# A scan kernel whose next group's projection, taps and Silu are issued one chunk earlier, over four chunks instead of three

## The chip, the cores and the metric

One NeuronCore of a Trainium2 chip runs one program. The metric is device time in microseconds (us). The times below are three executions of the kernel before, and one more execution was taken with the hardware profiler; every row of a trace is from that one.

## What is computed

The input is eight sequences of 1,024 tokens, 128 wide. Two layer norms come first, then two branches whose results are added to the input: a Mamba2 layer and a mixture of eight experts with two experts per token.

```python
xn = layernorm(x)                                   # used by both branches
zxbcdt = layernorm(xn, ln_w, ln_b) @ W_in.T         # z 256, xBC 512, dt 4
conv = conv_b + sum(pad(xBC)[k:k + l] * conv_w[:, k] for k in range(4))
xBC = conv * sigmoid(conv)                          # Silu: x 256, B 128, C 128
# state space scan, 4 heads of 64, in chunks (128 tokens here):
Y_diag = einsum(C, B, L, X);  states = einsum(B, decay_states, X)
Y_off  = einsum(C, states_prev, state_decay_out)    # the state runs from chunk to chunk
y = (Y_diag + Y_off + xs * D) * silu(z)
mamba = xn + rmsnorm(y) @ W_out.T
ffn = sum over the 2 best experts e: weight_e * down_e(silu(gate_e(xn)) * up_e(xn))
out = x + mamba + ffn
```

## The kernel before

The program has a stretch in which inputs are normalised and routed (to about 119 us), the scan (119 to 521 us), the experts (to about 785 us) and the sum of the parts. The change touches the scan alone, and the first slot of four programs.

In the scan a **chunk** is 128 tokens, a **group** four chunks (512 tokens) and a sequence two groups, so there are 64 chunks in 16 groups. The first and the last sequence are written out; the six between are a hardware loop (`over_sequences`). `q` is the number of a chunk within its group, 0 to 3, `nn` its number in all, `g` the half of the sequence.

While the chunks of one group are scanned, the next group is prepared. Its input projection makes six tiles of 128 x 512 in the order B, C, x0, x1, z0, z1 (`ORDER`). For each tile TensorE runs three matmuls into PSUM bank 0 (`project`, L712), ScalarE copies it out (`keep_proj`, L502), and for the first four tiles ScalarE makes the last of the four taps (`tap0`, L509) and VectorE adds the other three (`other_taps`, L999, 12 per group, their places in the chunks given by the table `FILL`). `halo` (L515) copies the three columns that the taps need from the group before. Then ScalarE runs the Silu over the four convolved tiles (`silu`, L523, 2,048 columns in one instruction) and over z (L524). Two tiles are projected in each of the chunks 0, 1 and 2; the Silu stands in chunk 3.

Each engine works in the order in which its program is written, and waits on semaphores. For one chunk j these are the programs:

- TensorE: `exponents(j+1)` (L722, L723), `front(j+1)` (C times B and three transposes, L731 and L733, reads the Silu's result; in chunk 3 it stands at the end), a `project`, `project_out(nn-3)` (L764, L766), `middle(j)` (L745, L748, L749: the products of the chunk and its state), `turn_y(nn-1)` (L756), a `project`.
- VectorE: `outputs(j-1)` (L1091, L1094, L1096: new state and y, from `middle`), `skip` and `gate` of chunk nn-2, `by_token(j+1)` (L1075 xdt, L1077, L1080 m_sb), with taps between them.
- ScalarE: `keep_out(nn-4)` (L563, L564), `decays(nn+1)` (L529, Exp), `row(nn)` (L556, normalised rows for the experts), the projection's copies and taps, `square(nn-2)` (L568).
- GpSimd: `state_k` (L424), small copies, a copy of the row that `row(nn)` wrote (L409), a scatter of it to memory (L414), `inputs_to_end(nn+1)` (L394, which writes xde), a second scatter (L414).

`middle(j)` waits for `outputs(j-1)` and for xde of chunk j. `project_out` waits for the last `keep_out`, since it has one PSUM bank. GpSimd's `inputs_to_end(nn+1)` stands behind the first scatter of chunk nn:

```python
pool.wait_ge(xn_done, nn + 1)           # row(nn) of ScalarE
nc.gpsimd.tensor_copy(rows[:, r, 1, 0:D], rows[:, r, 0, 0:D])
...
scatter(j % R, 0)
inputs_to_end(nn + 1, (j + 1) % 2)      # writes xde of the next chunk
scatter(j % R, 1)
```

Of the kernel before, what the change touches and what calls it, by code (L numbers as in the profile page):

```python
# [27 lines left out]
P = 128  # L28
# [23 lines left out]
ROW = D + 4  # L52
R = 4
TURN0, TURN1 = 2, MP // R
EPS = 1e-5
EXP_FLOOR = -104.0
MASKED = -1.0e30
# [2 lines left out]
def program(nc, x, ln_w, ln_b, w_in_t, w_dt, conv_w, conv_b, dt_bias, a_log, d_skip, rms_w, w_out_t,  # L60
            router, gate_w, up_w, down_w, out):
    ctx = ExitStack()
    with ctx:  # L63
        def sb(name, shape, dt=F32):
            return ctx.enter_context(nc.sbuf_tensor(name, shape, dt))
# [60 lines left out]
        state = sb("state", [P, DI])  # L126
        state_k = sb("state_k", [P, DI])
        small = sb("small", [P, 1432])
        x_hi = sb("x_hi", [P, 2, PS], F32R)
        x_lo = sb("x_lo", [P, 2, PS], F32R)  # L130
        rows = sb("rows", [P, R, K, ROW])
# [129 lines left out]

        @block.sync
        def _(sp):

            for i in range(8):
                sp.dma_start(x_sb[:, 8 * i:8 * i + 8, :], x[:, 8 * i:8 * i + 8, :]).then_inc(ld_x[i], 16)
# [81 lines left out]

        @block.gpsimd
        def _(pool):  # L350
            n = [0]

            def chain(ins):

                n[0] += 1
                ins.then_inc(pool_chain, 1)
                pool.wait_ge(pool_chain, n[0])
# [4 lines left out]
            pool.tensor_copy(rows[:, 0, 0, D:D + 1], tokid[:, 0:1]).then_inc(consts, 1)  # L362
            for t, v in ((ident, 0.0), (upper, 1.0), (strict_b, 1.0), (mask_b, 0.0)):
                chain(pool.memset(t[:, :], v))
            pool.memset(ones[:, :], 1.0)
            chain(pool.memset(ones_b[:, :], 1.0))
            chain(pool.affine_select(out=ident[:, :], in_=ident[:, :], compare_op=ALU.not_equal, fill=1.0, base=0,
# [83 lines left out]

        @block.scalar
        def _(act_e):
            A = nc.scalar.activation
            n = [0]

# [41 lines left out]
            def keep_proj(g6, i, par):  # L498

                act_e.wait_ge(proj_ps, g6 + i + 1)  # L500
                t = ORDER[i]
                A(proj[:, t, HALO:] if t < NCT else group_act(par)[:, t, :], bank[0][:, :], ACT.Identity,  # L502
                  bias=proj_b[:, t:t + 1]).then_inc(proj_done, 1)
# [5 lines left out]
                A(group_act(par)[:, t, :], proj[:, t, HALO:], ACT.Identity, bias=cb_c[:, t:t + 1],  # L509
                  scale=taps[:, t, HALO:]).then_inc(tap0_done, 1)  # L510

            def halo(g, par):

                src = proj[:, :, GT:] if par else xw_hi[:, 0:HALO].bitcast(F32).unsqueeze(1).broadcast_to([P, NCT, HALO])
                A(proj[:, :, 0:HALO], src, ACT.Copy).then_inc(halo_done, 1)  # L515
                act_e.wait_ge(halo_done, g + 1)

            def silu(g, par):
                act_e.wait_ge(taps_done, (g + 1) * NCT * HALO)
                act_e.wait_ge(proj_done, (g + 1) * NAT)  # L520
                conv, gate = (act[:, (par * NAT + t) * GT:(par * NAT + t + n) * GT]
                              for t, n in ((0, NCT), (NCT, NAT - NCT)))
                A(conv, conv, ACT.Silu).then_inc(silu_done, 1)  # L523
                A(gate, gate, ACT.Silu).then_inc(gate_silu, 1)  # L524

            def decays(nn, u):

                act_e.wait_ge(dd_done, nn + 1)
                A(l_sb[:, u, :], bank[2][:, :], ACT.Exp).then_inc(l_done, 1)  # L529


            act_e.wait_ge(e_done, 3)
            halo(0, 0)
            for i in range(NAT):
                keep_proj(0, i, 0)
                if i < NCT:
# [4 lines left out]
            A(tv[4], tv[3], ACT.Exp).then_inc(top2_exp, 1)  # L541
            silu(0, 0)
            decays(0, 0)
            act_e.wait_ge(dp_done, 1)
            A(tv[7], tv[6], ACT.Exp).then_inc(dp_exp, 1)
            act_e.wait_ge(norm_done, 2)
            act_e.wait_ge(st_zero, 16 * 8)
            act_e.wait_ge(slots_done, 1)

            def row(nn, r, uses):  # L550

# [14 lines left out]
            def square(nn, u):  # L566
                act_e.wait_ge(gate_done, nn + 1)
                A(sq[:, u, :], yg[:, u, :], ACT.Square).then_inc(sq_done, 1)  # L568

            def sequence(b):  # L570
                first, last = is_first(b), is_last(b)
                for j in range(SC):
                    nn, q, g = b * SC + j, j % GC, j // GC
                    more = not (last and g == 1)
                    nxt, g6 = b * 2 + g + 1, (b * 2 + g + 1) * NAT
                    if not (first and j < 4):
                        keep_out(nn - 4)
                    if not (last and j == SC - 1):
                        decays(nn + 1, (j + 1) % 2)
                    row(nn, j % R, None if first and j < R else b * 2 + j // R)  # L580
                    if more and q == 0:
                        halo(nxt, 1 - g)
                    if more and q < 3:
                        keep_proj(g6, 2 * q, 1 - g)
                    if more and q == 0:
                        tap0(g6, 0, 1 - g)
                    if more and q == 3:
                        silu(nxt, 1 - g)
                    if not (first and j < 2):
                        square(nn - 2, j % 2)  # L590
                    if more and q == 1:

                        tap0(g6, 2, 1 - g)
                    if more and q < 3:
                        keep_proj(g6, 2 * q + 1, 1 - g)
                    if more and q < 2:
                        tap0(g6, 2 * q + 1, 1 - g)
                    if last and g == 1 and q:
                        weights_high(q - 1)

# [46 lines left out]
        def _(pe):  # L647
# [77 lines left out]

            def front(b, j):

                if j % GC == 0:
                    pe.wait_ge(silu_done, b * 2 + j // GC + 1)
# [48 lines left out]
            mm(bank[5][:, :], ones_b[:, :], ohf, start=True, stop=True).then_inc(rank_ps, 1)  # L778
            exponents(0, 0)
            front(0, 0)  # L780
            pe.wait_ge(slots_done, 1)

            def sequence(b):
                first, last = is_first(b), is_last(b)
                for j in range(SC):
                    nn, q, g = b * SC + j, j % GC, j // GC
                    ahead = not (last and j == SC - 1)
                    more = not (last and g == 1) and q < 3
                    nxt = (b if g == 0 else b + 1), 1 - g, (b * 2 + g + 1) * NAT
                    if ahead:  # L790
                        exponents(b, j + 1)
                    if ahead and q < 3:
                        front(b, j + 1)
                    if more:
                        project(*nxt, 2 * q)
                    if not (first and j < 3):
                        project_out(nn - 3, (j - 3) % 2, first and j < 4)
                    middle(b, j)
                    if not (first and j < 1):
                        turn_y(nn - 1, (j - 1) % 2, first and j < 2)  # L800
                    if more:
                        project(*nxt, 2 * q + 1)
                    if ahead and q == 3:
                        front(b, j + 1)

            over_sequences(pe, sequence)
            project_out(NT - 3, (NT - 3) % 2, False)
# [47 lines left out]

        @block.vector
        def _(dve):
            V = nc.vector
            n = [0]

# [260 lines left out]
            def gate(nn, j, group):  # L1121
                ab, cs, u = group_act(j // GC), in_group(j), j % 2
                dve.wait_ge(skip_done, nn + 1)
                if j % GC == 0:
# [3 lines left out]
                                ALU.mult).then_inc(gate_done, 1)  # L1128


            FILL = (((0, 0), (0, 0), (0, 1), (1, 4)),
                    ((4, 5), (5, 6), (0, 0), (6, 8)),
                    ((8, 9), (9, 10), (10, 11), (11, 12)),
                    ((0, 0),) * 4)

            by_token(0, 0, lambda: None)

            def sequence(b):
                first, last = is_first(b), is_last(b)
                for j in range(SC):  # L1140
                    nn, q, g = b * SC + j, j % GC, j // GC

                    def fill(place):
                        if not (last and g == 1):
# [122 lines left out]
```

## Time and profile before

| | us |
|---|---|
| three runs | 836.32, 837.65, 840.09 (median 837.65) |
| the profiled execution, its own time | 835.0 |
| its span, first to last instruction | 833.0 |
| mean granted TensorE clock over the span | 0.942 |
| scan, about 119 to 521 | 402 |

In the views a row of the timeline is: start us, duration us, engine, line, operation, output and inputs, shapes, count, and in brackets the idle time before it with what ended it. PE is TensorE, DVE VectorE, ACT ScalarE, POOL GpSimd. L numbers are lines of the kernel before.

### The profile page before, as it was taken

What the parts mean: (1) busy time and instruction counts of PE and PEld (TensorE: products, weight loads), DVE (VectorE), ACT (ScalarE), POOL (GpSimd) and SP (SyncE); (2) the same over time, 40 slices, a digit from 0 to 9 for tenths busy, and PEclk for the clock granted to TensorE, in tenths of its full rate; (3) what the DMA queues carried; (4) which work ended last, traced back from release to release, by engine and by line L of the source; (5) the groups of instructions that cost most, each with busy time, mean ns of one, the idle gap of its engine ahead of it and who ended that gap; (6) DMA issues with size and microseconds to landing.
All of it is one profiled execution on the core that took longest, in us unless ns stands there. A gap on an engine that the chain in (4) does not pass through costs nothing. (4 is left out here: it accounts for less than half of the span.)

```text
span 833.0 us, 15618 instructions
## 1 busy us (share of the span) xinstructions
PE 649.0 (78%) x3782; PEld 533.2 (64%) x3783; DVE 593.9 (71%) x1486; ACT 462.6 (56%) x966; POOL 458.6 (55%) x615
## 2 busy tenths in 40 slices
PE   0794538899988998989988988798888889888400
PEld 0694226677666776767767767587777777777400
DVE  7787978988888888879888887455555555555222
ACT  0452537586877687766787774455555555555300
POOL 3000016667777777767777777055555555555543
PEclk9999999999999999989999997899999999999855
DMA  9970100000000000000000023133333333333099
GB/s 305 254 136 0 28 1 24 22 22 25 25 24 20 21 24 24 24 20 24 21 24 24 21 91 112 43 91 94 91 96 92 94 96 90 95 90 92 16 266 338
DMA packets 72135, 62.51 MB, mean 75 GB/s; under 512 B 9545, under 2 KB 65232, under 8 KB 72113
## 3 DMA queue, kind: packets, MB, share of 16 engines
q1 hardware_dynamic: 63408, 45.19, 20.8%
q0 software_dynamic: 8704, 17.06, 5.9%
q8 instruction: 9, 0.15, 0.1%
q14 instruction: 14, 0.11, 0.0%
HBM read 30.73 MB, written 32.54 MB: 76 GB/s over the span
## 5 line engine op out<-in xcount | busy, mean ns | idle before, releaser
L440 POOL DMA_INDIRECT moe_d<-raw,slot_st x144 | 141.7, 984 | 127.7 <-issue 124.6
L414 POOL DMA_INDIRECT slots_d<-rows,slot_st x128 | 144.9, 1132 | 64.5 <-POOL rows L409 32.0
L999 DVE SCALAR_TENSOR_TENSOR act<-raw,taps,act 128x512 f32<-128x512 f32 x192 | 156.3, 821 | 9.5 <-ACT act L509 8.0
L394 POOL TENSOR_TENSOR xde<-xdt,e_end 128x256 f32<-128x256 f32 x64 | 44.9, 701 | 131.7 <-DVE xdt L1075 130.0
L1189 DVE CAST x_hi<-bank 128x256 fp32r<-128x256 f32 x72 | 30.6, 425 | 101.8 <-PE bank L831 88.6
L745 PE MATMUL bank<-xdt,m_sb 128*128 128x64 f32 x512 | 73.5, 289 | 35.0 <-DVE y_sb L1096 25.5
L745 PEld LDWEIGHTS bank<-xdt,m_sb 128*128 128x128 f32 x512 | 65.3, 199 | 39.6 <-DVE y_sb L1096 28.8
L824 PE MATMUL bank<-xw_hi,x_hi 128*128 x144 | 64.0, 444 | 30.2 <-DVE x_lo L1191 30.2
L635 ACT ACTIVATE raw<-bank 128x256 f32<-128x256 f32 x72 | 28.2, 393 | 87.2 <-remote 80.6
L850 PE MATMUL bank<-act,raw 128*128 x576 | 76.1, 275 | 0.2 <-ACT raw L635 0.2
L850 PEld LDWEIGHTS bank<-act,raw 128*128 128x128 f32 x576 | 70.0, 192 | 0.5 <-issue 0.5
L623 ACT ACTIVATE l_sb<-bank 128x256 f32<-128x256 f32 x144 | 47.3, 382 | 36.5 <-PE bank L824 36.4
L1203 DVE SCALAR_TENSOR_TENSOR m_sb<-l_sb,rows,bank 128x256 f32<-128x256 f32 x144 | 62.2, 473 | 1.1 <-issue 1.1
L502 ACT ACTIVATE raw<-bank,proj_b 128x512 f32<-128x512 f32 x64 | 44.1, 689 | 30.9 <-PE bank L712 29.1
L568 ACT ACTIVATE sq<-yg 128x256 f32<-128x256 f32 x64 | 26.3, 410 | 59.6 <-DVE yg L1126 59.4
L1075 DVE TENSOR_TENSOR xdt<-bank,dts 128x256 f32<-128x256 f32 x64 | 26.5, 415 | 46.0 <-PE bank L733 46.0
L824 PE MATMUL bank<-xw_lo,x_hi 128*128 x144 | 57.3, 398 | 0.0
L824 PE MATMUL bank<-xw_hi,x_lo 128*128 x144 | 57.3, 398 | 0.0
L824 PEld LDWEIGHTS bank<-xw_hi,x_hi 128*128 128x128 f32 x144 | 27.3, 190 | 41.9 <-issue 37.4
L509 ACT ACTIVATE act<-raw,cols,taps 128x512 f32<-128x512 f32 x64 | 52.0, 812 | 1.7
L712 PE MATMUL bank<-xw_hi,w_hi 128*128 (+1 forms) x96 | 48.3, 503 | 5.5 <-ACT raw L502 3.2
L424 POOL TENSOR_TENSOR state_k<-state,e_tot 128x256 f32<-128x256 f32 x56 | 38.1, 680 | 20.2 <-DVE state L1094 10.6
(231 smaller groups left out, 1731.8 us busy)
## 6 DMA issues: line engine op xcount, KB each, us to landing
slots_d<-rows SPq DMA_DIRECT2D x8, 1188.0 KB, 14.9
rows<-slots_d SPq DMA_DIRECT2D x72, 132.0 KB
act<-moe_d SPq DMA_DIRECT2D x12, 512.0 KB, 7.4
x_sb<-in_x SPq DMA_DIRECT2D x8, 512.0 KB, 7.2
act<-in_x SPq DMA_DIRECT2D x64, 64.0 KB
out<-x_sb SPq DMA_DIRECT2D x8, 512.0 KB, 7.2
moe_d<-raw,slot_st POOLq DMA_INDIRECT x144
slots_d<-rows,slot_st POOLq DMA_INDIRECT x128
```

Of the source, the lines that this page charges most:

```text
L394: nc.gpsimd.tensor_tensor(by_head(xde[:, u, :]), by_head(xdt[:, u, :]), per_head(e_end, nn), ALU.mult).then_inc(xde_done, 1)
L414: nc.gpsimd.indirect_dma_start(out=slots_d, out_offset=bass.IndirectOffsetOnAxis(ap=slot_st[:, r, c:c + 1], axis=0), in_=rows[:, r, c, :], ...
L440: nc.gpsimd.indirect_dma_start(out=moe_d, out_offset=bass.IndirectOffsetOnAxis(ap=slot_st[:, r, c:c + 1], axis=0), in_=ym[r][:, c * D:(c + ...
L502: A(proj[:, t, HALO:] if t < NCT else group_act(par)[:, t, :], bank[0][:, :], ACT.Identity, bias=proj_b[:, t:t + 1]).then_inc(proj_done, 1)
L509: A(group_act(par)[:, t, :], proj[:, t, HALO:], ACT.Identity, bias=cb_c[:, t:t + 1], scale=taps[:, t, HALO:]).then_inc(tap0_done, 1)
L623: a = A(l_sb[:, r % 2, c * F:(c + 1) * F], bank[2 + 2 * (r % 2) + c][:, 0:F], ACT.Silu)
L712: m = mm(bank[0][:, :], w[:, c], v[:, bass.ds(b * SW + PADW + half * GT, GT)], start=(a == 0), stop=(a == 2))
L745: mm(bank[5][:, h * HD:(h + 1) * HD], m_sb[:, u, h * P:(h + 1) * P], xdt[:, u, h * HD:(h + 1) * HD], start=True, stop=True)
L824: gu = mm(bank[2 + 2 * (r % 2) + c][:, :], xs[:, r % 2, c * P:(c + 1) * P], w[:, bass.ds(ex * (2 * F), 2 * F)], start=(a == 0), stop=(a == 2))
L850: o = mm(bank[1 + 6 * (r % 2)][:, c * D:(c + 1) * D], ht[r % 2][:, (2 * c + f) * P:(2 * c + f + 1) * P], dn_sb[:, bass.ds(ex * (2 * D) + f ...
L999: V.scalar_tensor_tensor(out=group_act(par)[:, t, :], in0=proj[:, t, k:k + GT], scalar=taps[:, t, k:k + 1], in1=group_act(par)[:, t, :], o ...
L1203: h = V.scalar_tensor_tensor(out=m_sb[:, r % 2, c * F:(c + 1) * F], in0=l_sb[:, r % 2, c * F:(c + 1) * F], scalar=rows[:, r, c, D + 1:D + ...
```

## The change

The six tiles of a group are now prepared over four chunks. Tile 0 (B) of the group **after** the next one is projected in chunk 2, copied out and given its first tap there, and VectorE adds its other three taps in chunk 3. Tiles 1 and 2 follow in chunk 0, 3 and 4 in chunk 1, tile 5 in chunk 2. `silu` of the next group moves from chunk 3 to the end of chunk 2 on ScalarE; it is cut into the first 128 columns of each tile and the rest, and a Silu and an Exp of one column are put ahead of and behind it. `front` of the next group's first chunk moves ahead of `middle` in chunk 3. `exponents`, `decays` and `keep_out` that stood in chunk 3 move to the end of chunk 2. Before the loop, tile 0 of the second group is prepared. Each of four programs begins with an instruction that fixes the slot at which it starts in the instruction memory.

```diff
+HEAD = {"act": 123, "dve": 167, "pool": 179, "sp": 0}
@@ sync, gpsimd, scalar, vector: each its own
+            sp.addr_align(256, offset=HEAD["sp"], max_nops=0)
@@ scalar
-            def halo(g, par):
-                src = proj[:, :, GT:] if par else ...
+            def halo(g, par, pair):
+                t = slice(BT, CT + 1) if pair == 0 else slice(XT0, XT0 + 2)
...
             def silu(g, par):
+                A(warm[:, 2:3], warm[:, 0:1], ACT.Silu)
                 act_e.wait_ge(taps_done, (g + 1) * NCT * HALO)
                 act_e.wait_ge(proj_done, (g + 1) * NAT)
...
-                A(conv, conv, ACT.Silu).then_inc(silu_done, 1)
+                tiles = conv.rearrange("p (t n) -> p t n", t=NCT)
+                A(tiles[:, :, 0:P], tiles[:, :, 0:P], ACT.Silu).then_inc(silu_done, 1)
+                A(tiles[:, :, P:], tiles[:, :, P:], ACT.Silu).then_inc(silu_done, 1)
                 A(gate, gate, ACT.Silu).then_inc(gate_silu, 1)
+                A(warm[:, 1:2], warm[:, 0:1], ACT.Exp)
...
-                    if not (first and j < 4):
+                    if q < 3 and not (first and j < 4):
                         keep_out(nn - 4)
-                    if not (last and j == SC - 1):
+                    if q < 3:
                         decays(nn + 1, (j + 1) % 2)
                     row(nn, j % R, None if first and j < R else b * 2 + j // R)
...
-                    if more and q == 3:
-                        silu(nxt, 1 - g)
                     if not (first and j < 2):
                         square(nn - 2, j % 2)
...
+                    if q == 2:
+                        if not last:
+                            act_e.wait_ge(taps_done, nxt * NCT * HALO + 2 * HALO)
+                            halo(nxt + 1, g, 0)
+                            keep_proj(g6 + NAT, 0, g)
+                            act_e.wait_ge(front_done, nn + 2)
+                            tap0(g6 + NAT, 0, g)
+                        if not (first and j < 4):
+                            keep_out(nn - 3)
+                        if more:
+                            decays(nn + 2, j % 2)
+                            silu(nxt, 1 - g)
@@ tensor
-                    if ahead:
+                    if q < 3:
                         exponents(b, j + 1)
-                    if ahead and q < 3:
                         front(b, j + 1)
                     if more:
-                        project(*nxt, 2 * q)
+                        project(*nxt, 2 * q + 1)
                     if not (first and j < 3):
                         project_out(nn - 3, (j - 3) % 2, first and j < 4)
+                    if ahead and q == 3:
+                        front(b, j + 1)
                     middle(b, j)
                     if not (first and j < 1):
                         turn_y(nn - 1, (j - 1) % 2, first and j < 2)
-                    if more:
-                        project(*nxt, 2 * q + 1)
-                    if ahead and q == 3:
-                        front(b, j + 1)
+                    if more and q < 2:
+                        project(*nxt, 2 * q + 2)
+                    if q == 2 and not last:
+                        project(b + 1, g, (b * 2 + g + 2) * NAT, 0)
+                    if q == 2 and not (last and g == 1):
+                        exponents(b, j + 2)
@@ vector
-            FILL = (((0, 0), (0, 0), (0, 1), (1, 4)),
-                    ((4, 5), (5, 6), (0, 0), (6, 8)),
+            FILL = (((0, 0), (0, 0), (0, 0), (3, 5)),
+                    ((5, 6), (0, 0), (0, 0), (6, 8)),
                     ((8, 9), (9, 10), (10, 11), (11, 12)),
-                    ((0, 0),) * 4)
+                    ((0, 0), (0, 1), (1, 2), (2, 3)))
             by_token(0, 0, lambda: None)
+            other_taps(1, 1, 0, HALO)
```

## Rows read from the trace of the kernel before

**Rows 1.** Busy time by stretch: PE, PEld, DVE, ACT, POOL, clock, DMA, GB/s

```profile
120.00:520.00 400.00, 359.61 (x2080) 285.14 (x2080) 338.72 (x752) 286.50 (x540) 293.17 (x440) 0.95 0.10 31
```

**Rows 2.** Waits of VectorE, 120 to 520 us: total, times, longest

```profile
DVE xdt L1075 <- PE bank L733: 46.0, 16, 4.5
```

**Rows 3.** Timeline of ScalarE: the Silu of three groups, the first two and last

```profile
141.41 1.91 ACT L523 ACTIVATE act<-act 128x2048 f32<-128x2048 f32 x1
168.68 1.91 ACT L523 ACTIVATE act<-act 128x2048 f32<-128x2048 f32 x1
...
494.80 1.91 ACT L523 ACTIVATE act<-act 128x2048 f32<-128x2048 f32 x1
```

**Rows 4.** Timeline of VectorE, a chunk 3

```profile
246.75 0.42 DVE L1075 TENSOR_TENSOR xdt<-bank,dts 128x256 f32<-128x256 f32 x1 [2.35 <-PE bank L733]
```

**Rows 5.** Timeline of TensorE, one chunk 1, from middle to middle

```profile
256.04 1.10 PE L745 MATMUL bank<-xdt,m_sb 128*128 128x64 f32 x8 [0.91 <-DVE y_sb L1096]
...
258.04 0.48 PE L712 MATMUL bank<-xw_hi,w_hi 128*128 x1
...
258.90 0.49 PE L722 MATMUL bank<-dd_r,dd_l 10*128 10x512 f32 x1
...
259.55 0.38 PE L731 MATMUL bank<-act 128*128 128x128 f32 x2
...
260.92 0.68 PE L764 MATMUL bank<-wo_sb,yg 128*128 128x128 f32 x4
...
261.80 1.08 PE L745 MATMUL bank<-xdt,m_sb 128*128 128x64 f32 x8
```

**Rows 6.** Timeline of ScalarE in that chunk

```profile
259.01 0.69 ACT L502 ACTIVATE raw<-bank,proj_b 128x512 f32<-128x512 f32 x1 [0.36 <-PE bank L712]
259.73 0.82 ACT L509 ACTIVATE act<-raw,cols,taps 128x512 f32<-128x512 f32 x1
...
260.66 0.60 ACT L529 ACTIVATE l_sb<-bank 128x512 f32<-128x512 f32 x1
```

**Rows 7.** Timeline of ScalarE around the Silu of another group

```profile
241.89 0.51 ACT L556 ACTIVATE rows<-x_sb,tok 128x128 f32 x1
242.53 1.28 ACT L523 ACT_TABLE_LOAD   x1
243.83 1.91 ACT L523 ACTIVATE act<-act 128x2048 f32<-128x2048 f32 x1
245.65 1.04 ACT L524 ACTIVATE act<-act 128x1024 f32<-128x1024 f32 x1
246.59 0.40 ACT L568 ACTIVATE sq<-yg 128x256 f32<-128x256 f32 x1
...
247.06 0.16 ACT L564 ACTIVATE tok<-bank 128x1 f32 x1
247.23 1.28 ACT L529 ACT_TABLE_LOAD   x1
```

**Rows 8.** Timeline of GpSimd, from the row's copy to xde

```profile
250.21 0.28 POOL L409 COPY rows<-rows 128x128 f32<-128x128 f32 x1
251.30 1.03 POOL L414 DMA_INDIRECT slots_d<-rows,slot_st  x1 [0.81 <-POOL rows L409]
252.37 0.62 POOL L394 TENSOR_TENSOR xde<-xdt,e_end 128x256 f32<-128x256 f32 x1
```

**Rows 9.** Timeline of TensorE: the middle of a chunk 3 and of the next chunk 0

```profile
268.24 1.40 PE L745 MATMUL bank<-xdt,m_sb 128*128 128x64 f32 x8 [1.40 <-DVE y_sb L1096]
...
275.34 1.08 PE L745 MATMUL bank<-xdt,m_sb 128*128 128x64 f32 x8
```

**Rows 10.** Busy time of the microsecond from 269, columns as in rows 1

```profile
269.00:270.00 1.00, 1.00 (x6) 0.91 (x6) 0.19 (x1) 1.00 (x1) 1.00 (x4) 0.50 0.20 68
```

**Rows 11.** The page's DMA queues: packets, MB, share of 16 engines

```profile
q8 instruction: 9, 0.15, 0.1%
q14 instruction: 14, 0.11, 0.0%
```

More of the change, by code:

```diff
@@ L128, in program @@
         small = sb("small", [P, 1432])
+        warm = sb("warm", [P, 3])
         x_hi = sb("x_hi", [P, 2, PS], F32R)
@@ L350, in _ @@
         def _(pool):
+            pool.addr_align(256, offset=HEAD["pool"], max_nops=0)
             n = [0]
@@ L364, in _ @@
                 chain(pool.memset(t[:, :], v))
+            pool.memset(warm[:, 0:1], 0.0)
             pool.memset(ones[:, :], 1.0)
@@ L453, in _ @@
         def _(act_e):
+            act_e.addr_align(256, offset=HEAD["act"], max_nops=0)
             A = nc.scalar.activation
@@ L510, in tap0 @@
                   scale=taps[:, t, HALO:]).then_inc(tap0_done, 1)
-            def halo(g, par):
-                src = proj[:, :, GT:] if par else xw_hi[:, 0:HALO].bitcast(F32).unsqueeze(1).broadcast_to([P, NCT, HALO])
-                A(proj[:, :, 0:HALO], src, ACT.Copy).then_inc(halo_done, 1)
-                act_e.wait_ge(halo_done, g + 1)
+            def halo(g, par, pair):
+                t = slice(BT, CT + 1) if pair == 0 else slice(XT0, XT0 + 2)
+                src = proj[:, t, GT:] if par else xw_hi[:, 0:HALO].bitcast(F32).unsqueeze(1).broadcast_to([P, 2, HALO])
+                A(proj[:, t, 0:HALO], src, ACT.Copy).then_inc(halo_done, 1)
+                act_e.wait_ge(halo_done, g * 2 + pair + 1)
             def silu(g, par):
+                A(warm[:, 2:3], warm[:, 0:1], ACT.Silu)
                 act_e.wait_ge(taps_done, (g + 1) * NCT * HALO)
@@ L532, in _ @@
             act_e.wait_ge(e_done, 3)
-            halo(0, 0)
+            halo(0, 0, 0)
+            halo(0, 0, 1)
             for i in range(NAT):
@@ L543, in _ @@
             decays(0, 0)
+            halo(1, 1, 0)
+            keep_proj(NAT, 0, 1)
             act_e.wait_ge(dp_done, 1)
@@ L548, in _ @@
             act_e.wait_ge(slots_done, 1)
+            tap0(NAT, 0, 1)
             def row(nn, r, uses):
@@ L581, in sequence @@
                     if more and q == 0:
[L582 to L586, printed above, removed]
-                    if more and q == 3:
-                        silu(nxt, 1 - g)
+                        halo(nxt, 1 - g, 1)
+                        keep_proj(g6, 1, 1 - g)
+                        if not (first and j < 1):
+                            act_e.wait_ge(mid_done, nn)
+                        tap0(g6, 1, 1 - g)
+                    if more and q == 1:
+                        keep_proj(g6, 3, 1 - g)
+                    if more and q == 2:
+                        keep_proj(g6, 5, 1 - g)
                     if not (first and j < 2):
                         square(nn - 2, j % 2)
+                    if more and q == 0:
+                        keep_proj(g6, 2, 1 - g)
                     if more and q == 1:
                         tap0(g6, 2, 1 - g)
[L594 to L597, printed above, removed]
+                        tap0(g6, 3, 1 - g)
+                        keep_proj(g6, 4, 1 - g)
+                    if q == 2:
[10 more added lines that the diff above has]
+                            silu(nxt, 1 - g)
                     if last and g == 1 and q:
@@ L726, in front @@
             def front(b, j):
-                if j % GC == 0:
-                    pe.wait_ge(silu_done, b * 2 + j // GC + 1)
+                if j % GC < 2:
+                    pe.wait_ge(silu_done, (b * 2 + j // GC) * 2 + j % GC + 1)
                 ab, cs, fb = group_act(j // GC), in_group(j), bank[3 + j % 2]
@@ L780, in _ @@
             front(0, 0)
+            project(0, 1, NAT, 0)
             pe.wait_ge(slots_done, 1)
@@ L857, in _ @@
         def _(dve):
+            dve.addr_align(256, offset=HEAD["dve"], max_nops=0)
             V = nc.vector
@@ L1143, in fill @@
                     def fill(place):
-                        if not (last and g == 1):
+                        if q == 3 and not last:
+                            other_taps(b * 2 + g + 2, g, *FILL[q][place])
+                        if q < 3 and not (last and g == 1):
                             other_taps(b * 2 + g + 1, 1 - g, *FILL[q][place])
```

## The prediction

> **What bounds the kernel now.** I read the busy time by stretch first. Between 120 and 520 us, the scan, TensorE is busy for 359.6 of 400 us, VectorE for 338.7, GpSimd for 293.2 and ScalarE for 286.5 [rows 1]. No engine is full, so the question is which wait ends last. The waits of VectorE have one large entry: 46.0 us in 16 pieces, all of them xdt waiting for the transposes of `front` [rows 2]. That is one piece per group boundary, about 2.9 us each; the reader is to see one in place, 2.35 us [rows 4]. VectorE hardly waits anywhere else, so a group costs VectorE's work plus that stall. The Silu's starts give the period of a group: 494.80 less 168.68 over 13 groups is 25.09 us; the first, 168.68 less 141.41, is 27.27 [rows 3].
>
> Why VectorE stalls is read around the Silu [rows 7]. `silu` waits for VectorE's last tap, then pays a table load of 1.28 us and 1.91 us for 2,048 columns before `front` may start, and in that chunk VectorE has no taps to fill the time. The change goes at this: less Silu ahead of `front` (512 columns), the table load ahead of the wait, taps in chunk 3.
>
> **What it costs, step by step.** No work is removed. Added per group are two one-column activations, one more Silu piece, one more halo. What matters is the order, so I follow the new path from M, the start of `middle` in chunk 2, one row at a time.
>
> 1. TensorE. `middle` to the next projection takes 258.04 less 256.04 = 2.00 us; here that is now tile 0 of the group after next. ScalarE's copy of it starts at 259.01, M + 2.97 [rows 5, 6].
> 2. ScalarE, which in the new order does all of this before the Silu: copy and tap 0 and `keep_out`, 260.66 less 259.01 = 1.65 us, then `decays`, 0.60 [rows 6]. That is M + 5.22. The decays' matmuls (exponents, 258.90 to 259.55, 0.65 us, right behind the projection) are done by then [rows 5].
> 3. The table load begins 0.13 us after the operation ahead of it (241.89 + 0.51 to 242.53) and takes 1.28 [rows 7]: M + 6.63. A Silu of one column isn't in the trace. The nearest row is the one-column copy, 0.16 us; an upper bound is the 256-column square, 0.40 [rows 7]. I take 0.16, the same one column: M + 6.8. VectorE's last tap is due earlier: 338.7 us over 64 chunks are 5.3 us a chunk [rows 1], with three taps on the mean; chunk 2 has four, some 6.1, and can begin when `middle` of chunk 1 is done, at M - 3.6. So it ends at M + 2.5, a microsecond later if a tap waits for ScalarE. The load is not hidden behind the taps; ScalarE reaches the Silu late by itself.
> 4. First Silu piece: 2,048 columns take 1.91 and 1,024 take 1.04, 0.85 ns a column, so 512 take 0.61 [rows 7]. `front` starts at M + 7.45. TensorE meanwhile has `middle`, a projection, exponents and `project_out`, about 4.4 us of M + 7.45; it idles for 3 us, and `middle` of chunk 3 now stands behind `front`, at about M + 7.95.
> 5. ScalarE goes on: 1,536 columns in 1.47, the gate in 1.04, each starting 0.09 before the one ahead ends (243.83 + 1.91 against 245.65), the Exp load 0.13 + 1.28, one column 0.16 [rows 7]: M + 11.3. Only then comes `row` of chunk 3, which stood ahead of the Silu before: 0.51 us [rows 7], M + 11.7.
> 6. GpSimd waits for that row. From the row's copy to the end of xde it takes 252.37 + 0.62 less 250.21 = 2.78 us [rows 8]; a longer scatter makes it 2.9. So xde of the next chunk 0 is there at M + 14.6, and `middle` of chunk 0 waits for it. TensorE alone would be ready at M + 12.8 (`front` 0.5, `middle` and `turn_y` 2.0, exponents 0.65, `front` 0.5, a projection 0.86, `project_out` 0.88, from M + 7.45).
> 7. From there to the next M, TensorE runs two full chunks. One took 261.80 less 256.04 = 5.76 us without waiting for VectorE [rows 5]; 0.12 of it I take as `project_out` waiting for `keep_out`, which will come earlier: 5.64. VectorE needs less (2 and 3 taps), so TensorE sets this part: 11.3.
>
> The new period is 14.6 + 11.3 = 25.9 us, 0.8 above 25.09. VectorE still waits before xdt of chunk 0, about as long as now, and gets its slack back as idle time in chunks 0 and 1. Over 13 periods this is +10.4. The last of them has no tile of a group after next, so decays follow the exponents at about M + 2.8 and not M + 4.6: -1.8. The first period holds some 2 us of VectorE's one-time work for the experts, which its new slack hides: 25.9 against 27.27, -1.4. After the last Silu the late row costs once more: +1. Sum +8.2; against the profiled execution's 835.0 that is 843.2. The runs shown lie 1.3 to 5.1 above the profiled one, their median 2.65, so on the runs' scale I say 845.
>
> Bounds of the parts. The two one-column activations: 0.16 to 0.40 each, +0.5 us a period at most. A chunk of TensorE: 5.64 to 5.76, +0.25. If the row and xde don't end last, the period falls to 12.8 + 11.3 = 24.1. The start slots: the page shows 23 instruction packets in the whole span, 0.26 MB [rows 11], so the loops before hardly fetched anything again and fixing the slots has nothing large to win; for a loss, 0.1% of 16 engines' span over nine packets is about 1.5 us each, and 22 turns of the two loops of one engine would be 33 us if every turn fetched and nothing hid it. I take 0. The work put ahead of the loop costs nothing as long as TensorE and ScalarE wait there for the routing; uncovered it is one projection, a copy, a tap 0 and three taps, some 5 us once.
>
> On the table load the row shows 0.13 us ahead of it and the next activation 0.02 after it [rows 7]. The Trainium skill (ScalarE: Activation LUTs, What ACT_TABLE_LOAD costs) puts a drain of about 1.38 us on every switch beside the load's 1.28. By that the two switches on the path would add some 2.5 us a period; the trace of this kernel doesn't agree with it, and the sum goes by the row.
>
> **The rivals.** *Faster: the late row is harmless.* If xde is not what `middle` of chunk 0 waits for, because the ScalarE tail from Silu to row is shorter than the rows say or GpSimd makes it up, TensorE alone sets the period, 24.1 us: 13 times -1.0 and the two corner terms, about -16, so 821 on the runs' scale. Against it: the order of both programs is fixed and each piece has a row. It decides if the path of steps 2 to 6 is under 13.8 us, when the period falls below the old one.
>
> *No change.* The same path with all pieces at their least, or some of the clock's losses of before gone: a period of 24.95 to 25.6, a total within 4 us either way, about 838.
>
> *Slower still: the clock.* In the profile, after `middle` of a chunk 3 had waited 1.40 us, the granted clock was 0.50, the 1.2 GHz level, in the next microsecond [rows 9, 10], and from that `middle` to the next one in chunk 0 took 275.34 less 268.24 = 7.10 us [rows 9], 1.3 more than the 5.76 of a full chunk. Before the change this came at some boundaries only. The new order leaves TensorE idle for 3 us at every boundary. In the sum this is nearly free, since TensorE has 1.8 us to spare before xde. If the low clock lasts into chunk 0, the period is 25.9 + 1.3 = 27.2: 13 times 2.1 less 2.2, +25, so 863. The Trainium skill (TensorE: Matmul & The Clock Gate, HAM oscillation) says that a wait which returns in every turn of a loop brings the clock down in every turn.
>
> *The change does not do what it says*: the stall before xdt stays. That is part of my forecast, not apart from it.
>
> **How the numbers follow.** About 0.5%, 4.2 us, is what a measurement of this kernel can tell from no change. My forecast, a period of 25.6 to 26.5 (840 to 853): 0.46. The clock's spill: 0.07. No change: 0.22. Faster, with a period under 24.9: 0.25, more than the rows alone would give it, since a sum of a dozen waits in order can miss one that runs beside another. So slower 0.53, same 0.22, faster 0.25. The forecast's own range is 840 to 853. The 8 in 10 range reaches down into the faster case and up towards the clock's: 824 to 858.
>
> **What would show it.** In the profile after: the wait of xdt for `front` still near 2 us or more per boundary; a table load, then a short Silu, starting 6 to 7 us after `middle` of chunk 2; L556 of chunk 3 behind the second table load; a new entry of TensorE's `middle` waiting for GpSimd's xde, at each boundary; VectorE waiting for `middle` or taps in chunks 0 and 1; the group's period near 25.9; clock 0.50 after most boundaries. I am wrong if `middle` of chunk 0 doesn't wait for xde, or if the Silu starts on VectorE's last tap.

## The result, and the profile after

The kernel after takes 860.64 us (median of 10 runs, 859.35 to 865.69), the kernel before 836.43 in the same runs (833.41 to 840.09): a ratio of 1.0302, with a 95% interval of 1.0275 to 1.0328. The forecast was 845, in a range of 824 to 858. The sign was right, and the loss three times as large as forecast. The profiled execution took 860.7 us, with a span of 859.0. L numbers in the rows from here on are lines of the kernel that ran.

Rows 1 of before, answered by the kernel after, and a stretch of one group boundary; columns as there.

```profile
120.00:520.00 400.00, 356.54 (x1946) 291.56 (x1946) 331.83 (x721) 277.77 (x567) 259.53 (x406) 0.86 0.07 21
...
273.00:275.00 2.00, 1.02 (x8) 0.97 (x8) 1.50 (x4) 1.98 (x5) 1.81 (x3) 1.00 0.11 34
275.00:277.00 2.00, 1.10 (x5) 1.10 (x6) 0.00 (x0) 1.99 (x4) 0.65 (x3) 0.53 0.10 34
277.00:281.00 4.00, 4.00 (x16) 3.31 (x14) 2.55 (x6) 3.56 (x8) 0.29 (x1) 0.50 0.00 0
281.00:284.00 3.00, 3.00 (x10) 2.27 (x10) 2.60 (x7) 1.08 (x3) 2.46 (x3) 0.50 0.11 27
```

The granted clock of the scan went from 0.95 [rows 1] to 0.86. In the boundary it is 0.50, the 1.2 GHz level, from about 275 to 284 us, although TensorE is busy for all of 277 to 284. TensorE looks as busy as before, 356.54 of 400 us against 359.61, and part of that is the same work at the lower clock. Its idle time is much the same too, 43 us against 40, but more of it lies at the boundaries.

The waits of VectorE and TensorE, 120 to 520 us (total, times, longest):

```profile
DVE xdt L1108 <- PE bank L761: 35.6, 16, 3.2
```

```profile
PE bank L759 <- ACT act L532: 20.8, 14, 2.7
PE bank L792 <- ACT tok L579: 15.1, 12, 1.3
...
PE bank L773 <- POOL xde L399: 0.4, 1, 0.4
```

The stall that the change went at is still there, 35.6 us against 46.0 [rows 2]; to 548 us, where the scan is over, it is 37.4 us in 17 pieces. TensorE has two waits at each boundary: `project_out` for `keep_out` (L792, longest 1.3 us; before it was 0.4) and `front` for the first Silu piece (L759), which is new. The one that I forecast at each boundary, `middle` for xde, came once up to 520 us, with 0.4 us, and four times in the last groups, together 4.8 us.

One boundary on TensorE (answers [rows 9]), from M, the start of `middle` in chunk 2:

```profile
268.56 1.08 PE L773 MATMUL bank<-xdt,m_sb 128*128 128x64 f32 x8
...
270.53 0.48 PE L740 MATMUL bank<-xw_hi,w_hi 128*128 x1
...
273.47 0.68 PE L792 MATMUL bank<-wo_sb,yg 128*128 128x128 f32 x4 [1.26 <-ACT tok L579]
...
275.90 0.80 PE L759 MATMUL bank<-act 128*128 128x128 f32 x2 [1.41 <-ACT act L532]
...
277.13 1.81 PE L773 MATMUL bank<-xdt,m_sb 128*128 128x64 f32 x8
...
285.77 1.08 PE L773 MATMUL bank<-xdt,m_sb 128*128 128x64 f32 x8
```

The same boundary on ScalarE (answers [rows 6, 7]) and on GpSimd (answers [rows 8]):

```profile
271.51 0.69 ACT L508 ACTIVATE raw<-bank,proj_b 128x512 f32<-128x512 f32 x1 [2.48 <-PE bank L740]
...
273.22 0.60 ACT L540 ACTIVATE l_sb<-bank 128x512 f32<-128x512 f32 x1
273.83 1.28 ACT L526 ACT_TABLE_LOAD   x1
275.13 0.20 ACT L526 ACTIVATE warm<-warm 128x1 f32<-128x1 f32 x1
275.24 0.61 ACT L532 ACTIVATE act<-act 128x512 f32<-128x512 f32 x1
...
279.59 0.48 ACT L571 ACTIVATE rows<-x_sb,tok 128x128 f32 x1
```

```profile
280.24 0.29 POOL L414 COPY rows<-rows 128x128 f32<-128x128 f32 x1 [4.59 <-ACT rows L571]
...
282.39 0.62 POOL L399 TENSOR_TENSOR xde<-xdt,e_end 128x256 f32<-128x256 f32 x1
```

The Silu starts at M + 6.68, `front` at M + 7.34, and xde is done at M + 14.45. But `middle` of chunk 0 starts only at M + 17.21: nothing of xde's chain holds it, TensorE itself is late. The first eight matmuls of `middle` take 1.81 us at 277.13 and 1.08 at 285.77, at the full clock. This boundary is one of the late ones: over groups 2 to 14 `middle` of chunk 0 starts between M + 14.65 and M + 17.36, and the clock was at its lower level behind the waits at all 13 of these boundaries, against 7 of 13 before; from 140 to 480 us that is 102 us at the lower clock against 31.

The other loss is at the very start. SyncE's first input transfers, before and after the change:

```profile
0.81 3.84 SPq L266 DMA_DIRECT2D x_sb<-in_x  x8
```

```profile
3.48 4.90 SPq L269 DMA_DIRECT2D x_sb<-in_x  x6
```

Everything up to the scan keeps this delay: the last routing instruction of VectorE starts at 119.26 us before and at 123.67 after.

**Where the 26.0 us of the span went**, from VectorE's state updates of chunk 0. From group 2 to group 16 they are 24.76 us apart before and 26.69 after: 14 times 1.93, +27.0. The start is +4.4. From the last routing instruction to the first state update it is 9.4 before and 7.1 after, -2.3; the first group is -1.1; what follows the last group's first chunk is -2.0.

### The profile page after: what moved, and what is told of

Read it like the earlier page. It is cut to its first block, busy times and chain, and to the rows that moved or that the text cites. A ratio compares the mean times of both kernels' runs of the same rounds, so it can differ in the third digit from the quotient of the medians.

```text
span 859.0 us, 15778 instructions
## 1 busy us (share of the span) xinstructions
PE 669.5 (78%) x3782; PEld 560.2 (65%) x3783; DVE 600.8 (70%) x1486; ACT 470.0 (55%) x1030; POOL 444.8 (52%) x616
## 4 chain that ended last, share of the span: by engine, by line
PE 67%; DVE 12%; ACT 6%; issue 5%; POOL 3%; DMA 2%; SPq 2%; another core or an unknown queue 1%; ACTq 0%; POOLq 0%; DVEq 0%
PE bank L856 13%; PE bank L773 7%; PE bank L740 7%; PE bank L863 5%; PE bank L882 4%; PE bank L776 4%; PE bank L777 4%; PE bank L761 3%; PE bank L695 3%; PE bank L750 3%; PE bank L759 2%; PE bank L792 2%; ACT L526 2%; PE bank L871 2%; PE bank L751 2%
## 5 line engine op out<-in xcount | busy, mean ns | idle before, releaser
L419 POOL DMA_INDIRECT slots_d<-rows,slot_st x128 | 142.5, 1113 | 64.3 <-POOL rows L414 47.6
L856 PE MATMUL bank<-xw_hi,x_hi 128*128 x144 | 64.6, 449 | 26.3 <-DVE x_lo L1227 25.9
L773 PE MATMUL bank<-xdt,m_sb 128*128 128x64 f32 x512 | 79.7, 307 | 5.7 <-POOL xde L399 5.2
L773 PEld LDWEIGHTS bank<-xdt,m_sb 128*128 128x128 f32 x512 | 75.1, 224 | 6.5 <-issue 6.0
L414 POOL COPY rows<-rows 128x128 f32<-128x128 f32 x64 | 20.5, 321 | 76.5 <-ACT rows L571 76.5
L792 PEld LDWEIGHTS bank<-wo_sb,yg 128*128 128x128 f32 x256 | 40.1, 205 | 25.4 <-issue 20.5
L792 PE MATMUL bank<-wo_sb,yg 128*128 128x128 f32 x256 | 42.8, 293 | 17.2 <-ACT tok L579 15.7
L540 ACT ACTIVATE l_sb<-bank 128x512 f32<-128x512 f32 x64 | 38.5, 601 | 29.6 <-PE bank L751 29.5
L740 PE MATMUL bank<-xw_hi,w_hi 128*128 (+1 forms) x96 | 50.2, 523 | 5.6 <-ACT raw L508 3.2
```

Of the source, the lines that this page charges most:

```text
L419: nc.gpsimd.indirect_dma_start(out=slots_d, out_offset=bass.IndirectOffsetOnAxis(ap=slot_st[:, r, c:c + 1], axis=0), in_=rows[:, r, c, :], ...
L740: m = mm(bank[0][:, :], w[:, c], v[:, bass.ds(b * SW + PADW + half * GT, GT)], start=(a == 0), stop=(a == 2))
L773: mm(bank[5][:, h * HD:(h + 1) * HD], m_sb[:, u, h * P:(h + 1) * P], xdt[:, u, h * HD:(h + 1) * HD], start=True, stop=True)
L792: mm(bank[7][:, 0:D], yg[:, u, c * P:(c + 1) * P], wo_sb[:, c, :], start=(c == 0), stop=(c == 1))
L856: gu = mm(bank[2 + 2 * (r % 2) + c][:, :], xs[:, r % 2, c * P:(c + 1) * P], w[:, bass.ds(ex * (2 * F), 2 * F)], start=(a == 0), stop=(a == 2))
```

## The experiments

Theory A: ScalarE's order ahead of the Silu makes `front` late, TensorE idles, and the low clock behind it sets the boundary. Theory B, my forecast: the late row and xde set it. Theory C: the program slots cost the time. Ratios are to the kernel before on the same chip; the next four columns are means over groups 2 to 14, in us after M, and the fourth of them is the period from M to M; the clock is that of 140 to 480 us, the scan in every kernel.

| kernel | ratio (95%) | `front` of chunk 0 | xde of chunk 0 done | `middle` of chunk 0 | next M | clock |
|---|---|---|---|---|---|---|
| forecast | 1.010 (843.2 to 835.0) | 7.45 | 14.6 | 14.6 | 25.9 | |
| after | 1.0302 (1.0275-1.0328) | 7.35 | 14.48 | 16.13 | 27.05 | 0.85 |
| a1 no slots | 1.0196 (1.0143-1.0250) | 7.35 | 14.49 | 15.36 | 26.43 | 0.89 |
| a2 row early | 1.0295 (1.0261-1.0330) | 7.35 | 10.88 | 16.50 | 27.38 | 0.84 |
| a3 Silu first | 1.0143 (1.0109-1.0178) | 3.58 | 11.99 | 12.14 | 26.17 | 0.89 |
| a4 Silu first, row early | 0.9659 (0.9609-0.9708) | 4.26 | 8.13 | 10.98 | 22.97 | 0.97 |
| a5 TensorE busy | 1.0289 (1.0240-1.0339) | 7.35 | 14.47 | 14.62 | 26.90 | 0.95 |
| a6 as a4, no slots | 0.9645 (0.9602-0.9689) | 4.31 | 8.21 | 11.05 | 22.92 | 0.98 |
| a7 TensorE busy, row early | 0.9829 (0.9789-0.9869) | 7.35 | 11.44 | 13.06 | 23.93 | 0.99 |
| a8 no SyncE slot | one run, 854.69 to 836.54 | 7.35 | 14.48 | 15.57 | 26.58 | 0.88 |
| a9 as a6, `keep_out` early | 0.9611 (0.9581-0.9642) | 4.24 | 8.16 | 11.01 | 22.87 | 0.98 |

**No slots.**

```diff
-            sp.addr_align(256, offset=HEAD["sp"], max_nops=0)    # and those of pool, act_e, dve
```

> The kernel after without its four chosen program slots, the rest as it is. Theory A (the order on ScalarE ahead of the Silu, and the low clock that TensorE falls to behind it, make the group's period 27.05 us instead of 25.09): the slots do nothing in the scan, so the time stays within 0.5% of the kernel after, 857 to 865 us, and the period at 27. Theory C (the slots are a cost of their own: the scan begins 4.5 us later after the change, and nothing else in the change touches the stages ahead of it): 4 to 5 us are given back, 856 us, with the last routing instruction on VectorE back near 119 us. The changer's opposite hope (the slots gain) would show as a time above 865.

The start came back: first transfer at 0.81 us, last routing instruction at 119.11. That is theory C's 4 to 5 us, and about a sixth of the 26 us. The ratio fell by 0.0106, about 9 us, but by the two intervals that may be anything from 4 to 14 us. The trace has a period of 26.24 instead of 26.69 by the state updates, but it is of an execution of 851.75 us, and the other three took 854.77 to 863.69; a6 below doesn't repeat this part.

**The row early.** Theory B's chain shortened, nothing else.

```diff
                 A(tiles[:, :, 0:P], tiles[:, :, 0:P], ACT.Silu).then_inc(silu_done, 1)
+                between()                  # row of chunk 3; chunk 3 itself skips it
                 A(tiles[:, :, P:], tiles[:, :, P:], ACT.Silu).then_inc(silu_done, 1)
```

> The kernel after with one ScalarE instruction moved: the normalised row of a group's chunk 3 is written between the Silu's two pieces instead of behind the Exp table load, about 3.5 us sooner; front of chunk 3's successor is not touched. Theory B (my forecast: row, GpSimd's copy, the scatter and xde at M+14.6 set the middle of the next chunk 0, M being the start of middle in chunk 2): that chain ends near M+11, the middle of chunk 0 starts 1.8 to 3 us sooner in 15 groups, 861 becomes 815 to 834. Theory A (TensorE at the low clock is late by itself, at M+17.2 where xde is there at M+14.5): within 0.7% of the kernel after, 855 to 867.

xde came 3.6 us sooner, at M + 10.88, and `middle` of chunk 0 no sooner, at M + 16.50. The time did not change. Theory B falls as the thing that by itself sets this kernel.

**The Silu first.** Theory A's path shortened; the row stays where it was.

```diff
 tensor, chunk 2: exponents(b, j + 2) moves from behind middle to ahead of project_out
 scalar, chunk 2:
+                        if more: decays(nn + 2, j % 2)
+                        keep_out(nn - 3)
+                        if not last: halo(nxt + 1, g, 0)
-                            keep_proj(g6 + NAT, 0, g) ... tap0(g6 + NAT, 0, g)   # now between the Silu's pieces
                         if more: silu(nxt, 1 - g)
```

> The kernel after with the queues of chunk 2 in another order: TensorE issues the exponents of the next chunk 0 ahead of middle, so that ScalarE can take their decays ahead of middle too; ScalarE then runs keep_out, the halo, the Silu's table load and the first Silu piece, and takes tile 0 of the group after next (copy and tap) between the two Silu pieces. The row stays behind the Exp load. Theory A: the first Silu piece starts at about M+3.6, when the last tap is there, instead of M+6.7; TensorE does not idle, the granted clock in the scan goes back above 0.93, the chunk 2 to 3 step falls from 8.5 to about 5.6 and 3 to 0 from 7.7 to 6; the period falls to 23 to 24 us, and the time to 800 to 825. Theory B: the row still stands behind both Silu pieces and the load, now with tile 0's 1.4 us between them, at M+9 to M+10, so that xde comes at M+12 to 13: 1.5 to 2.5 us less a group, 825 to 838.

Half of the loss went, not all. Timeline of TensorE at a boundary (M is 269.52), and its waits from 120 to 520 us:

```profile
269.52 1.08 PE L779 MATMUL bank<-xdt,m_sb 128*128 128x64 f32 x8
...
273.09 0.47 PE L765 MATMUL bank<-act 128*128 128x128 f32 x2
...
273.72 1.00 PE L779 MATMUL bank<-xdt,m_sb 128*128 128x64 f32 x8
...
281.56 1.94 PE L779 MATMUL bank<-xdt,m_sb 128*128 128x64 f32 x8 [1.46 <-POOL xde L399]
```

```profile
PE bank L779 <- POOL xde L399: 21.6, 15, 1.6
PE bank L798 <- ACT tok L580: 19.5, 15, 1.6
...
PE bank L765 <- ACT act L532: 2.0, 2, 1.5
```

`front` starts at M + 3.6, here without waiting, and `middle` of chunk 3 at M + 4.2 instead of 8.5. Then the chain of my forecast appears: 15 waits for xde, which ends at M + 12, each behind a wait of `project_out` for `keep_out`. Behind this idle time the low clock is back one chunk later (0.51 from 281 to 285 us). The period is 26.17 us and not the 23 to 24 of theory A. So both theories have a part, and neither cause alone explains the loss. That needs the two moves together.

**Both moves.**

```diff
                         keep_out(nn - 3)
+                        its_row(1)                 # row of chunk 3, ahead of the table load
                         if not last: halo(nxt + 1, g, 0)
```

> The kernel before this one in the study (first Silu piece as soon as the last tap is there, 856.0 us on a chip whose kernel before ran 842.4) with one thing more: the row of chunk 3 is written ahead of the Silu's table load, as in the run that moved the row alone (868.7, no gain). There, the middle of chunk 0 waited for xde at M+12.0 behind the row. Theory now: two chains end within 3 us of each other at the next chunk 0, TensorE's behind a late front (M+17.2 with the low clock it brings) and the late row's (M+12 to 14.5), and either alone brings the wait and the low clock back; so only the two together gain. Expected: xde at about M+7, no wait of TensorE over 1.3 us at the boundary, granted clock in the scan above 0.95, period 23 to 24 us against 26.0 with one moved and 26.9 with the other: 807 to 828 us, below the kernel before. If the two are not in series (some third wait holds the boundary): 845 to 857.

> The same kernel as the other of this call with both moves, without the four program slots. In the run without slots the first input transfer began at 1.8 us and not at 6.5, and the scan at 119.1 and not at 123.7 us. If the slots cost only that jump at the start: 4.5 us less than with them, 0.5%. If they also cost in the scan (26.2 against 26.7 us a period was seen, on two chips): 8 to 12 us less.

Either move alone left the kernel 3.0% or 1.4% slower than the one before; the two together make it 3.4% faster. The period is 23.0 us, the clock 0.97, and `middle` of chunk 0 waits for xde no more, which is done 2.9 us earlier (at M + 8.1, not 7 as I expected). TensorE still waits at the boundaries, up to 1.6 us where I expected no wait over 1.3, from 140 to 480 us:

```profile
PE bank L803 <- ACT tok L580: 14.8, 14, 1.2
PE bank L770 <- ACT act L532: 10.2, 10, 1.6
```

Without the slots the first state update comes at 126.2 instead of 130.6 us, and the scan from first to last state update takes 362.4 instead of 363.1: the slots cost the jump at the start and nothing that shows in the scan. The difference of the two ratios lies inside their intervals.

**TensorE kept busy.** Nothing is moved; TensorE gets idle matmuls ahead of `project_out` and `front` of chunk 3, whose results nothing reads.

```diff
+                    if ahead and q == 3:
+                        fill_in(10, bank[3 + (j + 1) % 2])
                     project_out(nn - 3, (j - 3) % 2, first and j < 4)
+                    if ahead and q == 3:
+                        fill_in(12, bank[3 + (j + 1) % 2])
                         front(b, j + 1)
```

> The kernel after with 10 idle matmuls of TensorE ahead of project_out and 12 ahead of front in each chunk 3 (bf16, 256 columns, into the bank that front fills next), so that TensorE works through its 2.7 us of idle time while ScalarE comes to the Silu; no other work is moved, front stays where it is. The clock's share alone: the clock stays up, the stretch from front to the middle of chunk 0 takes 5.4 to 6 us instead of 9.9; then the late row sets that middle at about M+14.5 as the forecast had it, and the period is 25.5 to 26.3: ratio 1.005 to 1.018 to the kernel before instead of 1.030. If the low clock is a symptom and not a cause: 1.025 or more.

1.0289 lies where I put the case that the clock is only a symptom. The trace says otherwise. TensorE, M at 271.43, and the busy time by stretch (columns as in rows 1):

```profile
271.43 1.08 PE L773 MATMUL bank<-xdt,m_sb 128*128 128x64 f32 x8
...
277.24 1.47 PE L814 MATMUL bank<-mask_b,ident_b 128*128 128x256 bf16 x12
278.78 0.49 PE L759 MATMUL bank<-act 128*128 128x128 f32 x2
...
279.44 1.00 PE L773 MATMUL bank<-xdt,m_sb 128*128 128x64 f32 x8
...
286.05 1.08 PE L773 MATMUL bank<-xdt,m_sb 128*128 128x64 f32 x8 [1.47 <-POOL xde L399]
```

```profile
279.00:284.00 5.00, 5.00 (x33) 3.97 (x33) 4.22 (x11) 4.97 (x10) 0.29 (x1) 1.00 0.01 3
284.00:287.00 3.00, 1.53 (x16) 1.48 (x14) 2.15 (x6) 2.25 (x5) 2.58 (x3) 1.00 0.07 23
287.00:291.00 4.00, 4.00 (x15) 2.50 (x14) 3.70 (x7) 1.07 (x4) 2.97 (x7) 0.57 0.10 34
```

With the clock held up through 284 us, this is the forecast's boundary to a tenth of a microsecond or two: `front` at M + 7.35, TensorE through with `project_out` near M + 13, the wait for xde, `middle` at M + 14.62 on the mean. But behind that wait the clock is low, 0.57 from 287 to 291 us, and the two chunks that follow take 12.28 us on the mean instead of the 10.92 they take in after. The wait of 1.4 to 1.5 us is there at all 13 boundaries of groups 2 to 14 and the low clock behind it at 11; at the other two the chunks took 11.69 and 11.30 us, so the clock is the larger part of the difference and not all of it. What was won before `middle` of chunk 0 is paid back after it.

**TensorE kept busy and the row early**: the edits of a2 and a5, neither of which showed a gain alone.

> The kernel after with both of two edits that gained nothing alone: the row of chunk 3 between the Silu's pieces (1.0295 alone) and TensorE kept busy ahead of chunk 3's front by 22 idle matmuls (1.0289 alone). ScalarE's order ahead of the Silu is untouched, front stays at M+7.4. Theory of two chains and a clock: with the clock up TensorE is ready for chunk 0's middle at M+13.1, as it was in the busy run, and with the row early xde is there before it, so that nothing waits and nothing lets the clock down: period 13.1 + 11 = 24.1 to 24.6 us, against 24.8 in the kernel before; with the start 4.5 us later by the slots that makes a ratio of 0.985 to 1.003. If the low clock is not what links the two, or a third wait stands at M+14.5: 1.015 or more.

Its waits of TensorE from 140 to 480 us, all of them, and the clock of the stretches around one boundary:

```profile
PE bank L799 <- ACT tok L580: 1.7, 10, 0.2
PE bank L780 <- DVE y_sb L1144: 1.6, 1, 1.6
PE bank L799 <- issue: 0.5, 3, 0.2
PE bank L766 <- ACT act L532: 0.3, 1, 0.3
```

```profile
263.00:267.00 4.00, 3.75 (x32) 3.03 (x31) 3.37 (x9) 3.91 (x9) 2.58 (x5) 1.00 0.10 34
267.00:272.00 5.00, 5.00 (x34) 3.97 (x33) 4.33 (x11) 4.97 (x10) 3.80 (x5) 1.00 0.06 17
272.00:276.00 4.00, 4.00 (x29) 3.23 (x28) 3.28 (x7) 3.28 (x9) 2.99 (x6) 1.00 0.10 34
```

This is the run that decides about the clock. Against a2 it adds only matmuls that do no work, `front` is as late as in after, and the ratio falls from 1.0295 to 0.9829, about 39 us. `middle` of chunk 0 stands at M + 13.06 where the forecast had TensorE alone at M + 12.8. Nothing waits for xde here, and the low clock that a5 had behind that wait is absent too. The period is a little below what I expected (23.8 by the state updates, against 24.1 to 24.6).

**SyncE's slot alone removed.**

```diff
-            sp.addr_align(256, offset=HEAD["sp"], max_nops=0)
```

> The kernel after without SyncE's program slot alone; the slots of ScalarE, VectorE and GpSimd stay. In the trace of after, SyncE begins with a branch, its first DMA issue comes at 3.48 instead of 0.81 us and takes 2.35 us instead of 0.39. If that is what moves the scan's start: first issue at 0.8 us, first statistics on VectorE at 4.5 instead of 9.1, last routing instruction at 119.1 instead of 123.7, 4 to 5 us less in all. If the slots of the other engines make it: 123.5 as before.

The first transfer is issued at 0.81 us again and the last routing instruction starts at 119.52, with the other three slots in place. Of the 4.4 us all but 0.3 are SyncE's, by this one run's trace.

**`keep_out` ahead of the Exp load**, on the fastest kernel so far.

```diff
                 A(gate, gate, ACT.Silu).then_inc(gate_silu, 1)
+                behind()                   # keep_out of the group's chunk 0; the next chunk 0 skips it
                 A(warm[:, 1:2], warm[:, 0:1], ACT.Exp)
```

> The fastest kernel so far (both moves, no slots, 0.9645) with one more ScalarE step moved: chunk 0's keep_out runs behind the gate Silu, ahead of the Exp table load, instead of at the head of the next group. TensorE waited 1.16 us for it in project_out of chunk 0, once a group. If that wait still sets anything: 0.5 to 1.0 us less a group, 0.953 to 0.961. If VectorE is the bound of the scan by now (it is busy 89% of it): no change that can be told, 0.960 to 0.968.

```profile
140.00:480.00 340.00, 313.17 (x1945) 255.06 (x1945) 319.90 (x706) 275.02 (x568) 268.87 (x407) 0.98 0.11 34
```

0.9611 lies at the edge of both expectations, and its interval meets that of a6, so this doesn't tell them apart. The wait for `keep_out` in `project_out` is gone, and one of the same place for `square` has come instead (12.9 us in 13 pieces, against 15.3 in 15 for `keep_out` in a6). VectorE is busy for 319.90 of 340 us (94%), as in a6 (319.06), so it is the likely bound of the scan by now; no run tests that. At 804.55 us a9 is the fastest kernel of the study, 3.9% below the kernel before.

## Why the prediction was right in sign and wrong in size

**Steps 1 to 5 hold in their times.** M + 1.97 for the projection (forecast 2.00), 2.95 for its copy (2.97), 5.26 for the end of `decays` (5.22), 6.68 for the Silu (about 6.8), 0.61 for its first piece, 7.34 for `front` (7.45), the row's end at M + 11.5 (11.7). The one-column Silu took 0.20, inside its bounds. The Silu did not start on VectorE's last tap, which ended at M + 3.35. The idle time of step 4, 3 us in one piece, came in two, 2.67 in all: the wait of `project_out` for `keep_out` was not in it. `middle` of chunk 3, put at M + 7.95, came late already, at 8.57: `front` ran at the low clock.

**Step 6 failed in the sentence "TensorE alone would be ready at M + 12.8".** Its first half held: xde was there at M + 14.5 (14.6). But `middle` of chunk 0 didn't wait for it, which the prediction had named as a sign of being wrong. The sum for TensorE took every piece at the full clock, with 1.8 us to spare before xde. After two waits of 1.26 and 1.41 us the clock was at its lower level from `front` on, and TensorE took 8.8 us from `front` to `middle` of chunk 0 (16.13 less 7.35, means) instead of 5.35. The spare time became a delay of 1.65 behind xde. a7, where the clock stays up, measures the term as it was meant: M + 13.06, or 5.71 us from `front`. So the low clock cost 3.1 us of the 8.8, and the sum had it at nothing.

**Step 7 holds only without xde's wait.** Two chunks took 10.92 us in after (forecast 11.3), where the clock was up again. In a5, where `middle` of chunk 0 did wait for xde as forecast, they took 12.28. So the forecast's period of 25.9 was not to be had on the mean with either order of waits: the stall that step 6 wrote down, 1.8 us, measured 1.4 to 1.5 in a5, and the low clock was behind it at 11 of 13 boundaries. Where it wasn't, the period was 26.3 and 25.9. 27.05 in after and 26.90 in a5 are the two ways to pay.

**The rival that came true** is the clock's spill, 863 us with a chance of 0.07; the time was 860.6. That the two are so close is in part luck. The rival had the low clock lengthen a chunk by 1.3 us behind a wait for xde; it cost 3.1 us ahead of `middle` of chunk 0, with no wait for xde, the two chunks behind took 0.4 less than forecast, and the total also holds 4.4 us of the slots and the gains listed below. Its rows were the right ones [rows 9, 10], but I took the price of a single boundary, 1.3 us, as something that 1.8 us of slack absorbs, and did not ask what three idle microseconds at every boundary do to the pieces from which the slack was summed. The Trainium skill (TensorE: Matmul & The Clock Gate, HAM oscillation — how this bites in real kernels) describes a kernel whose wait for a transfer comes back in every turn of its loop and brings the clock down in every turn. The trace of after agrees, with the low clock at each of the 13 boundaries; a4's does not for its shorter waits, with 0.97 over the scan and the low clock at 3 of 13.

**The slots**, taken at 0, cost 4.4 us at the start. The bounds that I gave were for the loops; the first instruction of the engine that loads the input was not among them. The trace has the delay between SyncE's branch at 0.82 us and its first issue at 3.48, and in that issue, which takes 2.35 us instead of 0.39; that these are fetches of instructions is not shown.

**The sum.** Against the forecast's +8.2 the span grew by 26.0. The periods gave +27.0 where the terms for them were 10.4 less 1.8; the slots +4.4 for 0; start of the scan, first group and end -5.4 for -0.4. Work put ahead of the loop cost nothing that shows: the stretch from the last routing instruction to the first state update is 2.3 us shorter.

**The table load.** The Trainium skill (ScalarE: Activation LUTs, What ACT_TABLE_LOAD costs) puts a drain of about 1.38 us beside each load; by that, as an estimate, the Silu would have started near M + 8.1. The trace doesn't agree: the load begins 0.01 us after `decays` ends and the next activation 0.02 after the load, and the Silu starts at M + 6.68.

## What to carry to other kernels

When a change leaves TensorE idle at a place that comes back in every turn, price all that TensorE does behind it at the lower clock before calling any of it slack. Two chains that end within two or three microseconds of each other hide one another: shortening one shows nothing, or half, until the other is short too, so vary them together and read in the trace which one stands there now. Ahead of a late function on an in-order engine, move out what others don't need first; here that, with the row and `keep_out` moved too and without the slots, turned a 3% loss into a 4% gain with the same work (a9).

## What the runs showed of the hardware

- In these traces the low clock stands behind waits, on busy work. In after TensorE idled 1.26 and 1.41 us with one `project_out` between; the clock fell within the second wait, near 275 us, and TensorE then worked without a gap at 0.50 until 284. Twenty-two idle matmuls a boundary, 2.7 us of TensorE's time, took the scan's clock from 0.84 to 0.99 (a2, a7).
- The length of one wait doesn't settle what the clock does behind it. In the kernel before, `middle` of chunk 3 waited 1.4 us at five of the 13 boundaries, and the clock fell behind three of them; it waited about 0.8 us at seven, and fell behind three.
- A mean clock that is back to normal is no proof of a gain: a5 reads 0.95 like the kernel before, and is 2.9% slower.
- Fixing SyncE's start slot moved its first DMA issue from 0.81 to 3.48 us, made that issue take 2.35 us instead of 0.39, and moved with it the start of the scan by 4.4 us; the slots of ScalarE, VectorE and GpSimd without SyncE's showed no such delay (a8: 119.5 against 119.3 us).
- Open: why a1's and a8's period (26.24 and 26.40 us by the state updates) was below after's 26.69, while a6's (22.90) hardly differed from a4's (23.04). a1's runs differ by up to 11.9 us and a8 has one, so scatter between runs may be all of it.
